# Inputs on two queues, and the third slice of the weights' product as split parts, in a graph-attention kernel

### What does this kernel compute?

```python
def _layernorm(x, axis=-1, eps=1e-05):
    m = jnp.mean(x, axis=axis, keepdims=True)
    v = jnp.var(x, axis=axis, keepdims=True)
    return (x - m) / jnp.sqrt(v + eps)

# N = 4096, D = 512; x: (N, D), key, value: (N, D), adj: (N, N) of 0 and 1, weights (D, D), all float32
def gnn(query, key, value, adj_matrix, Wq, bq, Wk, bk, Wv, bv, Wm, bm):
    q = query @ Wq.T + bq
    k = key @ Wk.T + bk
    v = value @ Wv.T + bv
    scores = jnp.einsum('nd,md->nm', q, k) / q.shape[0] ** 0.5
    adj_scores = scores * adj_matrix
    adj_scores = jnp.where(jnp.abs(adj_scores) < 1e-05, -1000000000.0, adj_scores)
    prob = jax.nn.softmax(adj_scores, axis=-1)
    x = jnp.einsum('nm,md->nd', prob, v)
    return x @ Wm.T + bm

h = jnp.maximum(_layernorm(x, axis=-1), 0.0)
out = x + gnn(h, key, value, adj, Wq, bq, Wk, bk, Wv, bv, Wm, bm)
```

### What was edited?

The four loads of x are issued by ScalarE, right behind the square root with which it loads its table, and no longer by SyncE between the weights. SyncE's queue then carries the weights in order of slice. `UNSPLIT` goes from 3 to 2: slice 2 of Wm and of Wv is split into high and low parts too, and its product goes through `three`. ScalarE forms the two high parts ahead of the root of the variances, VectorE the two low parts behind the four statistics and ahead of the reciprocal. Slice 2's parts are kept in slot 5 of `parts`, slice 3's in slot 0.

```diff
--- before.py
+++ after.py
@@ -25,7 +25,7 @@
 ITEM = KC * CHUNK
 HALF = ITEM // 2
 WM, WV, WQ, WK = range(4)
-UNSPLIT = 3
+UNSPLIT = 2
 OPENING = 768
 
 RAW = 4
@@ -136,7 +136,8 @@
             return first_slices[:, at:at + P]
 
         def weight_part(i, part, k):
-            slot, at = (0, i) if i in (WM, WV) else ((1 if i == WQ else 3) + k // 2, k % 2)
+
+            slot, at = (5 * (KC - 1 - k), i) if i in (WM, WV) else ((1 if i == WQ else 3) + k // 2, k % 2)
             return parts[:, slot, part, at * CHUNK:(at + 1) * CHUNK]
 
         def piece_part(s, part):
@@ -181,9 +182,6 @@
             def _(sp):
                 def load_weight(i, k):
                     sp.dma_start(raw_weight(i, k), weights[bass.ts(KC * i + k, P), :]).then_inc(head_in[i][k], 16)
-
-                def load_x(t):
-                    sp.dma_start(rows[:, 0, t, :], x[bass.ts(t, P), :]).then_inc(x_in[t], 16)
 
                 def load_piece(s):
                     if s >= RAW:
@@ -205,12 +203,7 @@
                     sp.dma_start(first_slices[:, n * OPENING // 2:(n + 1) * OPENING // 2],
                                  opening[bass.ts(n, P), :]).then_inc(opening_in[n], 16)
                 sp.dma_start(first_slices[:, OPENING:2 * D], opening_rest).then_inc(opening_in[2], 16)
-                load_x(0)
-                load_weight(WM, 1)
-                load_weight(WV, 1)
-                for t in range(1, T):
-                    load_x(t)
-                for k in range(2, KC):
+                for k in range(1, KC):
                     load_weight(WM, k)
                     load_weight(WV, k)
                 for i in (WQ, WK):
@@ -452,8 +445,13 @@
 
                 act.wait_ge(eps_ready, 1)
                 nc.scalar.activation(std[:, 0:1], eps_bias[:, :], ACT.Sqrt).then_inc(root_there, 1)
+                for t in range(T):
+                    act.dma_start(rows[:, 0, t, :], x[bass.ts(t, P), :]).then_inc(x_in[t], 16)
                 act.wait_ge(ones_ready, 1)
                 nc.scalar.activation(ones_hi[:, :], ones[:, :], ACT.Copy).then_inc(ones_split, 1)
+                for k in range(UNSPLIT, KC - 1):
+                    weight_to_hi(WM, k)
+                    weight_to_hi(WV, k)
                 act.wait_ge(root_there, 1)
                 act.wait_ge(var_ready, T)
                 nc.scalar.activation(std[:, :], mean_var[:, :, 1], ACT.Sqrt, bias=eps_bias[:, :]).then_inc(std_ready, 1)
@@ -461,9 +459,8 @@
                 for t in NORM_BY_ACT:
                     nc.scalar.activation(rows[:, 1, t, :], rows[:, 0, t, :], ACT.Identity, bias=newton[:, t:t + 1],
                                          scale=rstd[:, t:t + 1]).then_inc(normed_too, 1)
-                for k in range(UNSPLIT, KC):
-                    weight_to_hi(WM, k)
-                    weight_to_hi(WV, k)
+                weight_to_hi(WM, KC - 1)
+                weight_to_hi(WV, KC - 1)
                 weight_to_hi(WQ, 0)
                 weight_to_hi(WQ, 1)
                 for k in range(KC):
@@ -554,6 +551,9 @@
                     dve.wait_ge(x_in[t], 16)
                     link(nc.vector.bn_stats(bn[:, t, :], rows[:, 0, t, :]))
                     nc.vector.bn_aggr(mean_var[:, t, :], bn[:, t, :]).then_inc(var_ready, 1)
+                for k in range(UNSPLIT, KC - 1):
+                    weight_to_lo(WM, k)
+                    weight_to_lo(WV, k)
 
                 dve.wait_ge(std_ready, 1)
                 link(nc.vector.reciprocal(rstd[:, :], std[:, :]))
@@ -569,9 +569,8 @@
                 for t in NORM_BY_DVE:
                     nc.vector.tensor_scalar(rows[:, 1, t, :], rows[:, 0, t, :], mean_var[:, t, 0:1], rstd[:, t:t + 1],
                                             ALU.subtract, ALU.mult).then_inc(normed, 1)
-                for k in range(UNSPLIT, KC):
-                    weight_to_lo(WM, k)
-                    weight_to_lo(WV, k)
+                weight_to_lo(WM, KC - 1)
+                weight_to_lo(WV, KC - 1)
                 weight_to_lo(WQ, 0)
                 for k in range(KC):
                     if k == KC - 1:
```

### What does the profiler show before the change?

How to read it: one execution, slowest core, us unless ns; L and a number is a source line. 1 busy time by engine, 2 the same in 40 slices (tenths; PEclk the granted TensorE clock), 3 DMA queues, 4 the chain that set the end, 5 groups by cost and what they waited for, 6 DMA issues and landing times.

```text
span 236.9 us, 2732 instructions; the slowest of 8 cores (235.4 to 236.9 us)
## 1 busy us (share of the span) xinstructions
PE 230.5 (97%) x1008; PEld 186.9 (79%) x1008; DVE 193.1 (82%) x208; ACT 136.1 (57%) x153; POOL 1.8 (1%) x10
## 2 busy tenths in 40 slices
PE   4999999999999999999999999999999999999995
PEld 3638887888888888888888888888888878888884
DVE  0367969664989888889886969999997999997962
ACT  2067863718767777766689979756319854100300
POOL 3000000000000000000000000000000000000000
PEclk9988999999999999999999999999999999999999
DMA  4999992253728375564842223224433540000022
GB/s 109 320 317 333 219 324 108 89 178 91 261 94 266 100 257 123 231 191 166 260 100 83 89 93 86 91 90 104 160 92 90 109 159 0 0 0 0 3 87 90
DMA packets 10333, 32.95 MB, mean 139 GB/s; under 512 B 1232, under 2 KB 1872, under 8 KB 9296
## 3 DMA queue, kind: packets, MB, share of 16 engines
q1 hardware_dynamic: 10320, 32.78, 44.4%
HBM read 31.73 MB, written 1.05 MB: 138 GB/s over the span
## 4 chain that ended last, share of the span: by engine, by line
PE 91%; DVE 4%; issue 2%; DMA 1%; ACT 1%; DVEq 0%; ACTq 0%
PE duo L243 53%; PE solo L243 30%; PE solo L262 3%; PE solo L256 3%; DVE scores L661 2%; DVE parts L543 1%; DMA scores<-opening 1%; PE duo L281 1%; DVE hq L543 0%; ACT hq L450 0%; DVE sums L676 0%; PE duo L306 0%; DVE solo L687 0%; DVE rows L811 0%; PE duo L334 0%
## 5 line engine op out<-in xcount | busy, mean ns | idle before, releaser
L243 PE MATMUL duo<-hq,parts 128*128 128x512 f32 x480 | 112.3, 390 | 0.0
L243 PEld LDWEIGHTS duo<-hq,parts 128*128 128x128 f32 x480 | 89.9, 188 | 18.7
L243 PE MATMUL solo<-turned,parts 128*128 128x512 f32 x192 | 46.8, 392 | 0.0
L243 PEld LDWEIGHTS solo<-turned,parts 128*128 128x128 f32 x192 | 36.0, 188 | 8.1 <-issue 0.7
L543 DVE TENSOR_TENSOR parts<-raw,parts 128x1024 fp32r<-128x1024 f32 x32 | 38.9, 1219 | 0.0
L243 PE MATMUL solo<-hq,parts 128*128 128x512 f32 x144 | 35.6, 392 | 0.3 <-DVE solo L687 0.3
L423 ACT ACTIVATE parts<-raw 128x1024 fp32r<-128x1024 f32 x32 | 33.3, 1048 | 0.0
L243 PEld LDWEIGHTS solo<-hq,parts 128*128 128x128 f32 x144 | 26.8, 188 | 6.2 <-DVE solo L687 0.7
L627 DVE TENSOR_TENSOR scores<-duo,rows 128x1024 f32<-128x1024 f32 x16 | 19.6, 1224 | 11.6 <-PE duo L243 11.4
L428 ACT ACTIVATE duo<-row_bc 128x1024 f32<-128x1024 f32 x16 | 16.4, 1027 | 21.6 <-DVE scores L627 21.6
L440 ACT ACTIVATE scores<-scores 128x1024 f32<-128x1024 f32 x16 | 16.9, 1056 | 13.3 <-DVE scores L661 13.2
(11 more groups left out here) (98 smaller groups left out, 176.3 us busy)
## 6 DMA issues: line engine op xcount, KB each, us to landing
raw<-stream SPq DMA_DIRECT2D x32, 512.0 KB, 4.1
rows<-adj_chunks SPq DMA_DIRECT2D x8, 1024.0 KB, 7.1
scores<-weights SPq DMA_DIRECT2D x14, 256.0 KB, 8.0
rows<-x SPq DMA_DIRECT2D x4, 256.0 KB, 7.1
rows<-x SPq DMA_DIRECT2D x1, 1024.0 KB, 8.5
out<-rows SPq DMA_DIRECT2D x3, 256.0 KB, 2.0
scores<-opening SPq DMA_DIRECT2D x2, 192.0 KB, 2.7
out_bias<-bm SPq DMA_DIRECT2D x1, 256.0 KB, 14.6
```

Source lines behind the costliest of these rows:

```text
L243: last = nc.tensor.matmul(to, w(a), m(b), start=start and n == 0, stop=stop and n == len(PARTS) - 1, skip_group_check=seeds)
```

### How fast was the old version?

| what | value |
|---|---|
| time, median of 3 runs | 238.66 us (238.34 to 259.51) |
| time of the profiled execution | 238.68 us |
| its spans, core by core | 235.4 to 236.9 us, core 7 the longest |
| mean granted clock | 1.000 on cores 0 to 3, 0.995 on cores 4 to 7 |
| TensorE busy on core 7 | 230.5 us, 97% of the span |
| VectorE / ScalarE busy on core 7 | 193.1 us (82%) / 136.1 us (57%) |
| first fp32 product of the head starts (core 7) | 3.30 us |

### Faster or slower?

Change in run time: +0.61%.

| | before | after |
|---|---|---|
| time, median of 8 runs each | 238.5 us | 239.88 us |
| ratio after to before, 95% interval | | 1.0061 (1.0043 to 1.0078) |
| spans of the profiled executions | 235.4 to 236.9 us | 236.8 to 238.1 us |
| mean granted clock, cores 0 to 3 / 4 to 7 | 1.000 / 0.995 | 1.000 / 1.000 |
| start of slice 1's product, core by core | 8.79 to 10.12 us, median 9.7 | 11.80 to 13.08 us, median 12.4 |

The kernel is slower by 0.6%, about 1.5 us. The change has moved the slowest core, too: core 7 before, core 1 after. Executions of about 260 us, in which some or all cores were granted about 0.88 of the clock on average, are left out of the ratio.

What follows compares the result with a forecast made beforehand. TensorE was taken to bound the head; with the cheaper product, earlier weights and 1.3 us idle, slice 2 ends near 17.5 instead of 17.72 us, 0.2 us or a little more gained: 238.3 us, range 236.9 to 239.6 us.

Steps and rivals of the forecast that it cites:

- the second queue brings slice 2's weights 1 us sooner, and nothing ahead of them changes: In the head, two queues share full DMA engines: slice 2's weights land near 12.3 us instead of about 13.4 us.
- TensorE idles 1.3 us ahead of slice 2: Before slice 2's product: statistics end near 13.4 us, low halves near 14.7 us, and TensorE idles 1.3 us until then.
- The product's saving, 1.3 to 1.5 us on the slow-clocked core: Slice 2's product: four fp32 products of 4.26 us become twelve f32r products of 2.73 us, arithmetic alone saving 1.3 to 1.5 us.
- The wait of 0.79 us for slice 2's weights: Ahead of slice 2 in the kernel before: TensorE waited 0.79 us for its weights, which landed about 13.4 us.
- The clock of the kernel before: Slice 2 before the change, 13.46 to 17.72 us: the profiled core's granted clock averaged 0.86.
- The way to the other side: In the head: x shares bandwidth with the weights, lands 1.5 us later than expected, delaying low halves and normalization, for 239.6 us.

### Why was the prediction wrong?

The prediction was 238.3 us, a hair faster; the measured time is 239.88 us, 0.6% slower.

**The step that failed: the second queue brings slice 2's weights 1 us sooner, and nothing ahead of them changes.** The weights' product has four slices, 0 to 3; slice 0 works on the opening loads, and slice 2, the third, is the one that is split. The prediction priced the second queue for slice 2's weights alone, and put at nothing what it does to the loads ahead of them on which TensorE was living: the opening and slice 1's weights. The main cause of the measured outcome is that all of x is in flight beside these. On core 0 ScalarE's queue had moved 0.69 MB of x by 7.3 us, when SyncE's had moved 0.53 MB; TensorE waited 2.87 us for the second half of the opening. Slice 1's weights landed at a median of 11.8 us over the cores instead of 9.3 us, and slice 1's product started at a median of 12.4 us instead of 9.7 us. The gain did not come either: slice 2's weights landed at a median of 13.3 us, before at 13.2 us.

In bytes: up to and with slice 1's weights, SyncE's queue of before carries 1.31 MB. The two queues of after let 2.10 MB through, as x's last part landed by 10.93 us on core 0, ahead of slice 1's weights (11.27 us). At the 266 to 302 GB/s that core 1's stretches show, the 0.79 MB between them is 2.6 to 3.0 us, by this estimate; the weights came 2.5 us later.

On cores 1, 5 and 6 TensorE did wait for slice 1's weights, 0.84 to 1.76 us. On the five others slice 0 itself ended so late that slice 1 followed without a wait: on core 0 slice 1 started at 13.08 us, 1.8 us behind its weights. There the wait for the opening cost more than its length. The 14 of slice 0's 16 product records that stand behind the opening's second half took 5.8 us, where they had taken 5.1 us, since they started 0.43 us apart until 12.6 us and only then 0.22 us apart; before the change the faster pace began at 8.3 us. A factor of two is what the two levels of TensorE's clock would give, but the profile's clock column reads 1.00 in both, so that this pace is the clock's is not shown.

Runs bear the main cause out. With the loads of x moved and nothing split, slice 1 started at 11.5 to 12.0 us, the transposes as late as with the whole change, and the four cores of one execution that stayed at full clock took 237.5 to 238.2 us against a median of 235.7 us before. With the split kept and x back in SyncE's queue, slice 1 started at 9.0 to 10.1 us and the ratio fell from 1.0061 to 1.0021. With everything in one queue but x ahead of slice 1's weights, slice 0 had no wait and slice 1 still started at 11.5 to 12.6 us: the bytes ahead of the weights suffice for the delay, whatever queue they are in. With the split and only x's first part on the second queue, slice 1's weights were on time, and slice 1 yet started at 11.3 to 11.8 us on three cores: a late opening suffices as well.

**The start of x's loads.** The program has x's loads behind ScalarE's table load, and the prediction never asked when they would really start. The trace of the changed kernel shows the first issue at 0.87 us, with the table load running from 0.73 us to 2.01 us: a DMA issue placed behind an activation did not wait for it. With a real wait for the activation (x from 2.27 us on) slice 1 came forward to 9.8 to 10.9 us. This was no remedy: x landed later, and TensorE waited 1.56 to 2.29 us for slice 2's low halves. On the three cores of the profiled execution whose clock stayed up the span was that of the whole change (237.1 to 238.0 us); on the five others the granted clock fell behind the waits, and the kernel took 241.87 us (ratio 1.0159).

**TensorE idles 1.3 us ahead of slice 2.** Right in size for the split, and hidden in the whole change. The low halves are the rests that VectorE forms for the split; the prediction had them wait for x's statistics. With the split alone TensorE waited 1.06 to 2.02 us there, but on core 0 the chain led through the landing of slice 2's weights, one high half (0.64 us) and the low halves (1.33 us), so the size came out by another path. In the changed kernel it didn't wait, since it came to slice 2 so late that the low halves were done. VectorE's order (low halves behind all four statistics) is a sharp edge, all the same: with x held back until the opening had landed, the last statistic started at 18.43 us and TensorE idled 7.94 us.

**The product's saving, 1.3 to 1.5 us on the slow-clocked core.** Right: 4.26 us before and 2.77 us after. On a core at full clock it is 3.67 against 2.77 us, 0.9 us. That is nearly all of what comes back by the transposes: slice 1 starts 2.7 us late by the medians, the transposes 1.7 us. With the split alone the wait for the operands took back more than that: among cores at full clock the median span was 236.4 us, against 235.7 us before.

**The wait of 0.79 us for slice 2's weights.** The prediction counted it as an idle time of TensorE before the change. It stood in a row of the weight loads (PEld), and the products went on beside it: in the stretch of core 7 from 9.80 to 13.44 us of the kernel before, PE is busy 3.64 of 3.64 us. On two of the other cores TensorE did wait there, 0.77 and 0.30 us. There was next to nothing to win on the slowest core from an earlier landing of those weights.

**The clock of the kernel before.** The lowered clock, 0.86 in slice 2 on core 7, was absent after. Before, too, only cores 6 and 7 of this one execution had it in slice 2; on the six others slice 2 took 3.6 to 3.7 us. Behind slice 2 too: the way from the transposes to the products with Wq took 5.09 us on core 7 before and 4.48 us on core 1 after, 0.61 us that the prediction had not priced. So the transposes are 1.79 us later on the slowest core (19.51 against 17.72 us), and the span is 1.2 us longer.

**The way to the other side.** The prediction's strongest way to slower was x landing 1.5 us later than expected (239.6 us). The outcome has its size but not its mechanism: x landed earlier than before (last part by 10.9 us on core 0), and it was the opening and slice 1's weights that were late. (Its own sum gives 239.8 us: 238.3 us and 1.5 us.)

What stays open: what set the slower pace of slice 0's first products, and what part of the late opening (6.1 us on four cores with a single part of x beside it) is due to bytes and what to the second queue as such.

### What carries over to other kernels?

Where loads are what TensorE waits for at the start, a second queue adds little or no bandwidth (here 266 GB/s with it and 221 GB/s without in core 1's first stretch, then 302 with and 343 without) but changes the order of arrival: sum the bytes that can be in flight ahead of each load that the critical engine waits for, over all queues. A load that is wanted later belongs behind the wanted ones in the same queue, or must wait for them; but held back too far it lands behind everything else, so price both ends. A cheaper product gains nothing when the operands it needs come later by as much as it saves or more, as the split alone shows (0.7 us longer by the medians of the cores at full clock, ratio 1.0021).

### What did the runs show of the hardware?

- A DMA issue of ScalarE began at 0.87 us, inside its table load (0.73 to 2.01 us) and ahead of the activation before it in the program (2.03 us).
- The second queue got more than its half: 0.69 MB against 0.53 MB up to 7.3 us on core 0.
- A gap of TensorE early on can lower the granted clock behind it, and not always: after gaps of 2.60, 2.13 and 2.81 us three cores ran slice 1 in 5.07 to 5.37 us, after gaps of 2.80, 2.87 and 3.31 us three others ran it in 3.67 us. Around a gap of 7.94 us, which ended at 20.66 us, the mean granted clock was 0.53 from 17.7 to 22.8 us, close to the lower of its two levels (1.2 GHz, where 1.00 is 2.4 GHz).
- In the first products of the kernel the starts stood 0.43 us apart and later 0.22 us, at a clock column of 1.00 in both; on core 0 the change came at 8.3 us before, and at 12.6 us when TensorE had idled 2.87 us in between.
- With only the queue of x moved, all eight cores were granted 0.81 from about 18 us to about 178 us, in an execution of 261.05 us. That the moved queue brings this about is not shown: the kernel before had cores at a mean of 0.88 in 7 of the 15 executions beside it. In another execution cores 2, 3, 6 and 7 alone were at that mean, and 0, 1, 4 and 5 at 0.998 and above.
